# A layernorm, gated shift-mix and feed-forward kernel on eight cores: W2's rows by small matmuls, shared value columns kept, the last tile in pieces, and products of the identity between the first transposes

## The diff under test

1. W2's rows: the four scaled rows are no longer stored and loaded as 512 KB broadcasts. Each is split into three bf16 pieces (12 rows of DRAM, one small load), and `row(j)` multiplies an indicator (12 x 128) with the pieces into `Op[j % 2]`; VectorE reads the row from PSUM. W2's blocks lie contiguously in w2t, with five more loads in flight through more staging buffers.
2. The 64 value columns that both halves need are kept in `vh` by ScalarE in the first half, and the second half's value group takes 1,024 columns in two chunks.
3. The last output tile's second half is in two pieces of 256 columns, the last of them in `Hp[0]`; the mean is subtracted on VectorE while GpSimd makes the root.
4. The first two groups begin before tile 3 is transposed; ten products of the identity, read by nobody, stand between the transposes of the first three tiles; weight loads and normalisations of the first pass are in another order.
5. `acc_turn` is two transposes of half the size; chains 6 to 8 are interleaved, and `y2_turn` stands ahead of `out_norm`.

```diff
-W2_SEQ = [0, 1, 9, 10, 11, 4, 2, 3, 7, 8, 5, 6, 0, 1, 9, 10, 7, 8, 5, 6, 0, 1, 9, 10, 5, 6, 0, 1, 5, 6, 0, 1]
+W2_SEQ = [12, 0, 1, 9, 10, 11, 4, 2, 3, 13, 7, 8, 5, 6, 0, 1, 9, 10, 11, 7, 8, 5, 6, 0, 1, 9, 10, 5, 6, 14, 1, 5]
...
+            def load_pieces():
+                for n in range(3):
+                    e.wait_ge(s_rs[n], 16)
+                e.wait_ge(s_w1u, 24)
+                e.dma_start(Sb[0][0:12, :], rs_d.ap()[:, :]).then_inc(s_rl, 16)
...
-            for i in range(4):
-                l1(i)
-                load_w(2 * i + 2)
-                load_w(2 * i + 3)
+            l1(0)
+            load_w(2)
+            l1(1)
+            load_w(3)
+            l1(2)
+            load_w(4)
+            load_w(5)
+            l1(3)
+            for g in range(6, 10):
+                load_w(g)
...
+            def early_group(kk, a, b):
+                c0 = 0 if kk == 0 else 32
+                for ko in range(KO):
+                    t = e.matmul(G[kk][:, a - c0:b - c0], wb[kk][:, ko * 128:(ko + 1) * 128],
+                                 y1A[:, ko * WA + a:ko * WA + b], start=(ko == 0), stop=(ko == KO - 1))
+                return t
...
-                        [(0, 363), (363, 363), (726, 362)]
+                        [(64, 512), (576, 512)]
...
-            for i in range(4):
-                fill_l1(i)
+            def warm(n):
+                for i in range(n):
+                    e.matmul(G[1][:, 1024:1536], id_b[:, :], _ap(id_b, 0, [[128, 128], [0, 4], [1, 128]]),
+                             start=True, stop=True)
+            fill_l1(0)
+            warm(2)
+            fill_l1(1)
+            warm(5)
+            fill_l1(2)
+            warm(3)
+            e.wait_ge(s_te, F["l1", 2] + 1)
+            e.wait_ge(s_w[0], 16)
+            early_group(0, 0, 384)
+            fill_l1(3)
+            e.wait_ge(s_w[1], 16)
+            early_group(1, 32, 384)
+            e.wait_ge(s_te, F["l1", 3] + 1)
+            early_group(0, 384, 512).then_inc(s_gmm, 1)
+            early_group(1, 384, 480).then_inc(s_gmm, 1)
...
+            def row(j):
+                if j == 0:
+                    e.wait_ge(s_gev, 180)
+                    e.wait_ge(s_ind, 5)
+                    e.wait_ge(s_rl, 16)
+                elif j == 1:
+                    e.wait_ge(s_te, F["acc", 14, 1] + 1)
+                else:
+                    e.wait_ge(s_w2u, 8 * (j - 1))
+                for oh in range(2):
+                    c = slice(oh * 512, (oh + 1) * 512)
+                    t = e.matmul(Op[j % 2][:, c], _ap(ind_b, j, [[4, 12], [0, 128]]), Sb[0][0:12, c],
+                                 start=True, stop=True)
+                t.then_inc(s_rb, 1)
...
-                    e.wait_ge(s_w2u, 16 * (oh + 1))
+                    e.wait_ge(s_w2u, 24 if oh == 0 else 32)
...
+                if mg == 0:
+                    row(0)
+                    row(1)
+                if mg in (12, 21):
+                    row(2 if mg == 12 else 3)
...
+            for q in range(2, 4):
+                for ko in range(32):
+                    t = e.matmul(Op[1][:, 512:768] if q == 2 else Hp[0][:, 0:256], h[:, ko * 512 + 384:ko * 512 + 512],
+                                 _ap(w2t, q * 8192 + ko % 8 * 1024 + ko // 8 * 256, [[32 * D, 128], [1, 256]]),
+                                 start=(ko == 0), stop=(ko == 31))
+                t.then_inc(s_omm, 1)
...
-                e.scalar_tensor_tensor(_ap(w2t, j * 8192 + qt * 256, [[32 * D, 128], [2048, 4], [1, 256]]),
-                                       _ap(row, 0, [[D, 128], [256, 4], [1, 256]]), oddT[:, c:c + 1],
-                                       _ap(W2BUF[b], 0, [[D, 128], [256, 4], [1, 256]]),
-                                       MUL, ADD).then_inc(s_w2u, 1)
+                e.scalar_tensor_tensor(w2t[:, i * D:(i + 1) * D], Op[j % 2][:, :], oddT[:, c:c + 1],
+                                       W2BUF[b][:, :], MUL, ADD).then_inc(s_w2u, 1)
...
-            chain(6)
+            step_a(6)
+            step_b(6)
+            step_c(6)
+            step_a(7)
+            step_b(7)
+            step_c(7)
+            step_d(6)
+            step_e(6)
             out_stats(0)
...
             for sub in range(3):
                 y2(6 + sub)
+                y2_turn(6 + sub)
                 out_norm(sub)
-                y2_turn(6 + sub)
```

More of the change, by code:

```diff
@@ L36 @@
 SB = 16512
+L1_AT = [(0, 0), (0, 2), (0, 4), (1, 0), (1, 2), (1, 4)]
 def _ap(t, off, dims):
@@ L173, in build_nc @@
         s_as = sem("s_as")
-        s_at = sem("s_at")
+        s_at = [sem(f"s_at_{i}") for i in range(2)]
         s_ai = sem("s_ai")
@@ L192, in build_nc @@
         s_yst = sem("s_yst")
-        s_e = [sem(f"s_e_{i}") for i in range(3)]
+        s_ry = sem("s_ry")
+        s_rt = sem("s_rt")
+        s_rs = [sem(f"s_rs_{i}") for i in range(3)]
+        s_rl = sem("s_rl")
+        s_rb = sem("s_rb")
+        s_ind = sem("s_ind")
+        s_e = [sem(f"s_e_{i}") for i in range(2)]
         s_w1s = [sem(f"s_w1s_{i}") for i in range(3)]
         s_w1u = sem("s_w1u")
-        s_w2s = [sem(f"s_w2s_{i}") for i in range(12)]
+        s_w2s = [sem(f"s_w2s_{i}") for i in range(15)]
         s_w2u = sem("s_w2u")
@@ L205, in build_nc @@
         s_res = sem("s_res")
+        s_x2 = sem("s_x2")
+        s_sub = sem("s_sub")
         s_xr = sem("s_xr")
@@ L225, in build_nc @@
         y2T = [at(f"y2T{i}", 163840 + 8192 * i, [128, KO * 512], BF16) for i in range(2)]
+        rt = at("rt", 163840, [128, D], F32)
+        rp = [at(f"rp{i}", 167936 + 2048 * i, [128, D], BF16) for i in range(2)]
         an = [at(f"an{i}", 172032 + 4096 * i, [128, D], F32) for i in range(2)]
@@ L360, in load_w2 @@
             def load_w2(i):
-                if i == 0:
+                if i == 1:
                     e.wait_ge(s_yt[1], yt(3))
-                elif i == 1:
+                elif i == 2:
                     e.wait_ge(s_x1[0], 32)
                     e.wait_ge(s_y2, 4)
[L366 to L375, removed]
+                elif 3 <= i < 6:
+                    e.wait_ge(s_gmm, (172, 174, 177)[i - 3])
+                elif 6 <= i < 10:
+                    e.wait_ge(s_w1u, (30, 31, 32, 32)[i - 6])
+                elif 10 <= i < 12:
+                    e.wait_ge(s_gmm, (179, 180)[i - 10])
+                elif 12 <= i < 14:
+                    e.wait_ge(s_st[i - 12], 128)
+                elif i == 29:
+                    e.wait_ge(s_x1[0], 48)
+                    e.wait_ge(s_y2, 6)
+                elif i >= 14:
                     e.wait_ge(s_w2u, w2_prev(i) + 1)
@@ L427, in sync_prog @@
                     load_e(1)
+                if g == 99:
+                    store_piece(1)
+                if g == 101:
+                    store_piece(2)
                 for n, U in enumerate(W1_U):
@@ L602, in pool_prog @@
                     load_w(p + 10)
+                if p == 20:
+                    e.memset(ind_f[:, :], 0.0).then_inc(s_ind, 1)
+                    for n in range(3):
+                        e.wait_ge(s_ind, n + 1)
+                        e.affine_select(out=ind_f[:, :], in_=ind_f[:, :], compare_op=AluOpType.not_equal,
+                                        fill=1.0, base=-4 * n, pattern=[[-1, 4]],
+                                        channel_multiplier=1).then_inc(s_ind, 1)
+                    e.wait_ge(s_ind, 4)
+                    e.tensor_copy(ind_b[:, :], ind_f[:, :]).then_inc(s_ind, 1)
+                if p == 97:
+                    e.wait_ge(s_ry, 1)
+                    e.tensor_tensor(rt[0:16, :], S[0][0:16, :], rp[0][0:16, :], SUB).then_inc(s_rt, 1)
+                if p == 99:
+                    e.wait_ge(s_ry, 2)
+                    e.tensor_tensor(rt[0:16, :], rt[0:16, :], rp[1][0:16, :], SUB).then_inc(s_rt, 1)
                 if p == 5:
                     e.wait_ge(s_te, F["l1", 9] + 1)
[L605 to L608, removed]
+                    e.tensor_copy(_ap(y1B, 32, [[KO * WB, 128], [WB, KO], [1, 32]]),
+                                  _ap(y1A, 1136, [[KO * WA, 128], [WA, KO], [1, 32]])).then_inc(s_y1c, 1)
                 for dgi in range(8):
@@ L630, in pool_prog @@
             chain(4)
-            chain(5)
+            r1(6)
+            r2(6)
+            r1(7)
+            r2(7)
+            r3(6)
             ro(0)
-            chain(6)
+            r1(8)
+            r2(8)
+            r3(7)
             ro(1)
-            chain(7)
+            r3(8)
             ro(2)
@@ L642, in pool_prog @@
                     ro(i)
-            for i in range(11, 16):
+            for i in range(11, 15):
                 ro(i)
+            e.wait_ge(s_ov, 16)
+            rstd(ots[1], 0, 128).then_inc(s_or, 1)
         def tensor_prog(e):
@@ L791, in tensor_prog @@
                     output(b, sub, 0)
-                    output(b, sub, 1)
+                    if b < 3 or sub < 3:
+                        output(b, sub, 1)
+            for q in range(2, 4):
```

(77 more changed lines are left out.)

151 lines of the change are left out of this document (79 added, 72 removed).

## What the kernel has to compute

```python
x = x + _layernorm(_L0_attn_ref(_layernorm(x), gate_W, value_W, gamma, beta))
x = x + _layernorm(_L0_ffn_ref(_layernorm(x), W1, b1, W2, b2, scale))
# _L0_attn_ref: x (2, 8192, 1024), SHIFTS = (-32, -16, -4, -1, 1, 4, 16, 32)
v = jnp.einsum('bld,ed->ble', x, value_W)
stacked = jnp.stack([v] + [jnp.roll(v, -s, axis=1) for s in SHIFTS], axis=2)
gates = jax.nn.sigmoid(jnp.einsum('bld,ed->ble', x, gate_W)).reshape(B, L, 9, D)
out = jnp.sum(stacked * gates, axis=2)          # then layernorm * gamma + beta
# _L0_ffn_ref: H = 4096
lt = x[:, 1:17, :]; even = lt[:, ::2, :]; odd = lt[:, 1::2, :]
m1 = (even[:, :4, :, None] * odd[:, :4, None, :]).reshape(Bx, Hx, Dx)
m2 = (even[:, 4:, :, None] * odd[:, 4:, None, :]).reshape(Bx, Dx, Hx)
h = gelu(x @ W1.T + scale * jnp.einsum('bsd,bhd->bsh', x, m1) + b1)
out = h @ W2.T + scale * jnp.einsum('bsh,boh->bso', h, m2) + b2
```

## Baseline

| what | value |
|---|---|
| time, median of 3 runs | 1086.61 us (1084.7 to 1088.83) |
| the profiled execution's own time | 1087.35 us |
| its span (slowest core, core 4) | 1085.6 us (cores: 1072.3 to 1085.6) |
| TensorE busy | 1034.9 us, 95% |
| VectorE busy | 639.4 us, 59% |
| ScalarE busy | 375.2 us, 35% |
| GpSimd busy | 257.2 us, 24% |
| chain that ended last | PE 74%, DMA 9%, DVE 8%, issue 3% |
| mean granted TensorE clock, slowest core | 0.989 of full speed |

### Profiler output for the unedited kernel

The page is one execution under the profiler, slowest core; times in us unless marked ns, Lnnn a source line. Parts: engine busy times, 40 slices in busy tenths (PEclk is TensorE's granted clock), DMA queues, the critical chain, the costliest instruction groups (busy, mean ns, idle before and its releaser), DMA issues.

```text
span 1085.6 us, 15538 instructions; the slowest of 8 cores (1072.3 to 1085.6 us)
## 1 busy us (share of the span) xinstructions
PE 1034.9 (95%) x5423; PEld 533.3 (49%) x5472; DVE 639.4 (59%) x693; ACT 375.2 (35%) x464; POOL 257.2 (24%) x433
## 2 busy tenths in 40 slices
PE   3999999999999999999999899998999999999996
PEld 1566666666664444444444344343444444444442
DVE  2756566656655988888879896675543454320032
ACT  3635344444443443333333334003420243023200
POOL 4431223122211532243414030222221132110011
PEclk9999999999999999999999999998999999999998
DMA  9499786976779599997996679565342234210012
GB/s 209 113 187 156 120 123 99 147 112 101 111 106 193 111 156 187 228 153 201 211 224 162 217 230 306 172 174 165 98 136 98 84 105 118 74 67 20 1 59 77
DMA packets 107067, 152.28 MB, mean 140 GB/s; under 512 B 47920, under 2 KB 64304, under 8 KB 106992
## 3 DMA queue, kind: packets, MB, share of 16 engines
q1 hardware_dynamic: 41968, 98.86, 29.1%
q0 software_dynamic: 23040, 41.95, 26.2%
q10 hardware_dynamic: 41984, 10.49, 7.0%
HBM read 157.43 MB, written 25.30 MB: 168 GB/s over the span
## 4 chain that ended last, share of the span: by engine, by line
PE 74%; DMA 9%; DVE 8%; issue 3%; POOL 2%; ACT 2%; ACTq 1%; SPq 0%; DVEq 0%; POOLq 0%
PE G L720 40%; PE Hp L760 15%; PE Op L774 15%; DMA y2T<-Sb 3%; DMA an<-w 3%; PE G L702 2%; DMA HX<-w 2%; DVE w2t L940 1%; DMA xs<-xin 1%; DVE gb L857 1%; ACTq L1092 1%; DVE bnb L801 1%; DVE bnb L802 1%; DVE acc L866 1%; DVE S L903 1%
## 5 line engine op out<-in xcount | busy, mean ns | idle before, releaser
L720 PE MATMUL G<-y1B,wb 128*128 128x512 bf16 (+1 forms) x1319 | 278.2, 370 | 4.3 <-ACT gb L1190 2.9
L720 PE MATMUL G<-y1A,wb 128*128 128x347 bf16 (+1 forms) x1680 | 254.3, 313 | 2.6 <-ACT gb L1187 2.4
L760 PE MATMUL Hp<-y2T,w1t 128*128 128x512 bf16 x1000 | 225.3, 385 | 5.8 <-DMA y2T<-Sb 4.5
L774 PE MATMUL Op<-w2t,h 128*128 128x512 bf16 x1024 | 223.7, 381 | 4.3 <-DVE w2t L940 2.3
L720 PEld LDWEIGHTS G<-y1A,wb 128*128 128x128 bf16 x1680 | 163.2, 97 | 93.5 <-issue 4.1
L720 PEld LDWEIGHTS G<-y1B,wb 128*128 128x128 bf16 x1344 | 131.0, 98 | 148.5 <-issue 3.9
L857 DVE TENSOR_TENSOR gb<-gb,v 128x2048 f32<-128x2048 f32 x60 | 137.4, 2290 | 97.4 <-ACT gb L1187 76.9
L760 PEld LDWEIGHTS Hp<-y2T,w1t 128*128 128x128 bf16 x1024 | 101.5, 99 | 128.8 <-issue 11.5
L774 PEld LDWEIGHTS Op<-w2t,h 128*128 128x128 bf16 x1024 | 100.5, 98 | 126.8 <-issue 7.4
L866 DVE TENSOR_TENSOR acc<-acc,gb 128x1024 f32<-128x1024 f32 (+1 forms) x120 | 148.0, 1233 | 16.6 <-DVE gb L857 5.5
L552 POOL DMA_DIRECT2D wb<-wg x160 | 87.5, 548 | 285.4 <-PE G L720 272.0
(11 more groups left out here) (84 smaller groups left out, 612.9 us busy)
## 6 DMA issues: line engine op xcount, KB each, us to landing
wb<-wg POOLq DMA_DIRECT2D x160, 256.0 KB, 7.2
HX<-w SPq DMA_DIRECT2D x35, 512.0 KB, 7.7
xs<-xin SPq DMA_DIRECT2D x17, 512.0 KB, 6.3
an_d<-an SPq DMA_DIRECT2D x16, 512.0 KB, 5.5
S<-xo SPq DMA_DIRECT2D x16, 512.0 KB, 4.1
S<-an_d SPq DMA_DIRECT2D x16, 512.0 KB, 4.5
x_d<-S SPq DMA_DIRECT2D x16, 512.0 KB, 2.9
S<-x_d SPq DMA_DIRECT2D x16, 512.0 KB, 3.5
```

Of the source, the lines that this page charges most:

```text
L720: t = e.matmul(G[g % 2][:, b * 512:b * 512 + n], wb[g % NW][:, ko * 128:(ko + 1) * 128], src[:, ko * w + c:ko * w + c + n], start=(ko == 0 ...
L760: t = e.matmul(Hp[m % 3][:, :], w1t[:, ko * H + mg * 128:ko * H + (mg + 1) * 128], y2T[b % 2][:, ko * 512:(ko + 1) * 512], start=(ko == 0) ...
L774: t = e.matmul(Op[i % 2][:, oh * 512:(oh + 1) * 512], h[:, ko * 512 + sub * 128:ko * 512 + (sub + 1) * 128], _ap(w2t, oh * 16384 + ko * 25 ...
```

## Forecast, written ahead of the run

TensorE is busy 1034.9 of 1085.6 us, so gains lie only in idle time, lower clock or fewer columns. 5 + 1.7 + 9 + 1.9 - 0.9 = 16.7, about 1 more: 1068.5 us, range 1060 to 1079.

## Measured

The edit saved 1.6% of the run time.

The changed kernel takes 1071.12 us (median) against 1086.61 us for the kernel before. The ratio of the two is 0.9843, with a 95% interval of 0.9813 to 0.9873, or 17 us less (the medians differ by 15.5 us).

The account below looks back on a forecast made before the run.

Parts of the forecast that it names:

- interleaving the chains hides GpSimd's steps and helps: Between first and second hidden pass: two interleaved layernorm chains hide their GpSimd steps, one reason for the 9 us expected back.
- its 9 us at this boundary: Between first and second hidden pass: 9 of 11.4 us of TensorE's waits and lower clock come back.
- two were priced, at 0.9 us: Two further row products cost TensorE 0.9 us, subtracted from the gain.
- The start: Up to the first four groups: early groups, clock raised by products in idle gaps, input tiles landing sooner; 5 us saved.
- earlier normalisations: First pass: normalisations placed earlier save about 1 us more, on top of the sum of 16.7 us.
- The 6.2 us: First four groups: their 14,848 columns would take 6.2 us at the long matmuls' pace, against 8.95, so 2.7 us are clock.
- The value groups: Second half of the gates: value groups take 1024 columns in place of 1088, 8 times 0.2 us, 1.7 us saved.
- The tail: At the end, 6.3 us of VectorE's steps: small last pieces and the two-step finish save 1.9 us.
- The feared other side: First pass idles some 6 us on late weights, ScalarE's copies delay gate evictions: 1092 us; slower by over 0.5% had 0.04.

## Review

### Why the prediction was right in its sum, and what it had wrong

The forecast was 1068.5 us (1060 to 1079), 18 us less; measured were 1071.1 us and a ratio of 0.9843, 17 us less. Its terms add up to 17.7 us, which gives 1068.9. Below, a stretch is a mean of the eight cores of one execution; where they are left alone, the start and the first output tiles differ by up to 1.2 us from one kernel to another.

**The main cause** of the gain is that W2's 32 blocks are finished 11.0 us earlier (57.7 us after the first hidden matmul, not 68.7), so that the layernorm chains that follow on VectorE deliver the next tiles in time. Chain 6, the first of them, also has its input sooner: VectorE waited 2.5 us for it behind W2's last block and now waits 0.2, since the new buffers leave its place free after W2's 24th block and not its 31st. The stretch from the first output tile to the next hidden pass fell from 67.5 to 57.4 us in the mean of the cores, and the blocks after it by 1.1 us; on the slowest cores the 5 us window at their start had a granted clock of 0.59 before, behind 4.5 us in which TensorE stood idle, and has 1.00 now. Shown by putting back W2's old buffers and the four broadcast rows of 512 KB, with the chains of the kernel before: the stretch is 66.5 us again; with the same chains but without those loads and with the new buffers it is 56.4. Of the 11.0 us of W2's end, 7.9 are the loads of the rows and 3.0 the buffers, in kernels with interleaved chains (68.6 us with both back, 60.7 with the buffers alone). How the 10.1 us of the stretch divide between them with serial chains was not measured.

**The step that failed: interleaving the chains hides GpSimd's steps and helps.** The prediction counted it, with the transpose moved ahead of the normalisation, among the reasons for its 9 us at this boundary. The two were undone together, with the loads that feed the chains. In the changed kernel the stretch is then 56.4 us and not 57.4, a difference that does not stand out, and the ratio 0.9852 and not 0.9843; in a kernel with the rows' loads and the old buffers back it is 66.5 and not 72.3, 5.8 us shorter. So the step helped in neither kernel and harmed in one. VectorE's waits for GpSimd did shrink, from 6.4 to 2.9 us between 655 and 740 us on the slowest cores, but chain 8's input needs the buffer of chain 6's sum and arrives 8.8 us after that sum is made, and the new order put this wait, and more steps, ahead of the addition of the first output residual, which frees a PSUM buffer of TensorE: from W2's end to that addition it is 29.2 us, with serial chains 20.9. The term itself came out above its size in the means of the cores (10.1 and 1.1 us) and below it between the two slowest (5.5 and 2.3), since the rows and the buffers alone do all of it. Of the products that make W2's four rows, two were priced, at 0.9 us; on the slowest core all four stand inside the first hidden pass and hold TensorE for 2.0 us. That stretch is 57.7 us at least before and 59.0 after; only the means agree (58.9 and 59.0), because a wait for the last accumulated block, 1.4 to 3.8 us before, is mostly 0.3 now.

**The start**, forecast at 5 us and about 1 more for the earlier normalisations, brought 4.5 us in all. The early groups are 2.3 us of it (with them late again the full-width groups began at 63.5 us, not 61.2), the identity products 1.1 us (62.3 us without them), and the remaining 1.1, if the parts add, the order of loads and normalisations. Without the products eight matmuls of 384 columns take 2.72 us, with them 1.46. The Trainium skill, in "TensorE: Matmul & The Clock Gate", Part 1, says that matmuls start N / 1.2 GHz apart while the array is cold: that would be an estimate of 2.56 us for eight of 384 columns. The trace agrees: the next instruction starts 2.51 us after the first of them. What the forecast's sum had not weighed is that part of the faster pace is lost again to weights: with the products TensorE waits 0.3 to 1.6 us for them, without the products not at all, and of the 1.9 us by which the group after the first two then begins later only 1.1 us is left at the end of the passes. The 6.2 us that the forecast gave the first four groups at full pace does not quite come out of its own figures, a mean over matmuls of 512 and of 363 columns, which give 6.1; at 216 ns for 512 columns, the pace of an undisturbed hidden pass, it is 6.3 us.

**The value groups**, forecast at 1.7 us, brought 1.8 to 2.2 where nothing else disturbed the stretch: on the shortest cores the second half is 284.3 us and was 286.1, and one block of ten groups with its turn takes 35.41 us (401.33 to 436.74) and took 35.69 (410.75 to 446.44), eight times 0.28. In the mean of the cores the second half is nevertheless 2.2 us longer. VectorE waits for W1's blocks there, before 1.5 to 19.7 us on a core, after 4.8 to 28.3. On core 4 of the changed kernel, 320 to 610 us:

```profile
DVE w1t L1036 <- DMA HX<-w: 28.3, 5, 12.1
```

On the core with 4.8 us the stretch is 284.3 us, on this one 296.5. But a core with 13.8 us of these waits had 284.4 us too, so the waits are a likely cause and not a shown one. In the kernels that had other parts undone the mean of this stretch was 288.7 to 292.3 us, whichever part it was. Why W1's loads land later than before stays open; no run isolated it.

**A term that was missing: the turns** of the accumulated blocks, now two transposes of half the size. The first half of the gates fell from 256.4 to 253.5 us. With the turn of each block as one transpose again, issued right behind the second split, it was 257.1 us: a 3 us issue on ScalarE, followed by another transpose's, held up the gate evictions, and TensorE waited 2.0 to 3.9 us for gates on each core, where the changed kernel has no such wait. Whether the smaller size or the later place does it was not taken apart. The forecast passed over this part of the diff. It fills the gap that the longer second half made, so that a sum with one term missing and one given back still landed within 3 us of the time: that was luck.

**The tail**, forecast at 1.9 us, brought 1.0: VectorE's steps, read as 6.3 us in the forecast, shrank from 6.2 to 4.8 us, and the rest behind the last matmul grew by 0.4. The feared other side, late weights and ScalarE's extra copies, did not come: TensorE waits at most 1.6 us for weights in any core, and no wait at all is left between the start of full width and the second half, where the copies were added.

### What to carry to other kernels

A stall far behind a stage may be paid for by the stage's traffic: look which loads the engine ahead of it waited on, and take bytes off that queue before reordering the engine's work, and look which staging buffer the next stage's input has to wait for. Before interleaving chains, follow each one's buffers, since a chain that reuses another's buffer brings its wait to the place where it is put; and count an instruction that issues a transpose as work of the engine that also evicts. When a change has several parts, compare stretches between marks on all cores, as whole times hide a term that cancels another.

### What was not expected of the hardware

One DMA transpose of 128 x 2048 16-bit values held ScalarE's sequencer for 3.3 us in the median of seven (1.4 to 3.9 us) in the kernel before, one of half the size for 1.2 to 1.5 us on the slowest core of the changed kernel. At the start of the kernel the granted clock in the profile does not show the slow pace. In the kernel without the identity products, on its slowest core, eight matmuls of 384 columns from 18.79 us on took 2.72 us, and 1.46 us with the products. The window in which they start (its length, busy time and count of TensorE, its weight loads, VectorE, ScalarE and GpSimd, granted clock, DMA share, GB/s):

```profile
18.79:21.30 2.51, 2.51 (x8) 1.16 (x9) 0.46 (x1) 0.95 (x1) 1.85 (x4) 1.00 1.00 272
```

Eight started in 2.51 us, 314 ns each, where at 2.4 GHz 512 columns take 216 ns; the record says 1.00. Behind the idle time at 740 us of the kernel before it says 0.59, and the pace agrees (6 matmuls of 512 columns in 2.52 us). So at the start the pace is to be read from durations.
